# Block products read straight from the Gram matrix's PSUM bank, columns in natural order, all engine orders made anew

**Trace summary.** How to read it: one execution, slowest core, us unless ns; L and a number is a source line. 1 busy time by engine, 2 the same in 40 slices (tenths; PEclk the granted TensorE clock), 3 DMA queues, 4 the chain that set the end, 5 groups by cost and what they waited for, 6 DMA issues and landing times.

```text
span 235.1 us, 4380 instructions; the slowest of 8 cores (231.3 to 235.1 us)
## 1 busy us (share of the span) xinstructions
PE 192.7 (82%) x1430; PEld 137.8 (59%) x1430; DVE 184.4 (78%) x531; ACT 133.2 (57%) x305; POOL 82.1 (35%) x145
## 2 busy tenths in 40 slices
...
GB/s 126 262 290 258 18 176 100 93 139 150 153 36 45 1 47 120 103 33 169 60 65 1 3 102 33 83 8 1 92 21 72 0 0 3 1 3 0 89 92 45
DMA packets 32642, 18.18 MB, mean 77 GB/s; under 512 B 26924, under 2 KB 28780, under 8 KB 32620
## 3 DMA queue, kind: packets, MB, share of 16 engines
...
## 4 chain that ended last, share of the span: by engine, by line
DVE 37%; DMA 24%; PE 21%; issue 7%; SPq 6%; ACT 4%; DVEq 0%; POOL 0%; ACTq 0%
DVE blkt L354 9%; DMA U<-tri_d 6%; DVE blkU L357 6%; DVE cacc L1004 5%; DMA wt<-in_wa 5%; PE bank L623 5%; DVE xall L357 4%; DMA tri_d<-xall 3%; DMA wot<-in_wo 3%; DMA tri_d<-blkU 3%; DVE BP L1050 2%; DMA HX<-rows 2%; SPq L433 2%; PE bank L687 2%; PE bank L717 2%
## 5 line engine op out<-in xcount | busy, mean ns | idle before, releaser
L1004 DVE SCALAR_TENSOR_TENSOR cacc<-bank,cwt,cacc 128x256 f32<-128x256 f32 (+3 forms) x56 | 32.9, 591 | 5.9 <-ACT cacc L823 5.6
L551 PE MATMUL bank<-xnT,wt 128*128 128x259 f32 (+1 forms) x96 | 33.6, 488 | 3.0 <-DMA wt<-in_wa 2.1
L462 POOL TENSOR_TENSOR cacc<-cacc,last_tap 128x256 f32<-128x256 f32 x16 | 11.8, 736 | 66.6 <-DVE cacc L1004 66.5
L551 PEld LDWEIGHTS bank<-xnT,wt 128*128 128x128 f32 x96 | 18.5, 205 | 11.4 <-issue 6.7
L562 PE MATMUL bank<-wg,xnT 128*128 128x512 f32 x32 | 17.5, 677 | 1.1 <-DVE raws L1197 1.1
L484 POOL TENSOR_TENSOR fo<-fx,nhalf 128x8 f32<-128x8 f32 x4 | 6.6, 1643 | 32.5 <-DVE fx L1115 32.5
L357 DVE TENSOR_TENSOR blkU<-blkU,blkt 128x126 f32<-128x126 f32 (+22 forms) x46 | 14.8, 322 | 1.1
L623 PE MATMUL bank<-wot,outs 128*128 128x256 f32 x64 | 14.9, 381 | 0.8 <-DMA wot<-in_wo 0.8
L354 DVE TENSOR_TENSOR blkt<-blkU,blkB 128x126 f32<-128x126 f32 (+22 forms) x46 | 14.2, 310 | 1.2
L357 DVE TENSOR_TENSOR xall<-xall,blkt 128x126 f32<-128x126 f32 (+22 forms) x46 | 13.3, 289 | 1.1
L623 PEld LDWEIGHTS bank<-wot,outs 128*128 128x128 f32 x64 | 11.8, 190 | 3.5 <-issue 1.9
...
## 6 DMA issues: line engine op xcount, KB each, us to landing
...
```

The costliest lines, as they stand in the source:

```text
L462: pool.tensor_tensor(a, a, last_tap[t % 2][:, :], ALU.add).then_inc(C["tapped"].sem(n), 1)
L551: mm = pe.matmul(bank("P", t, n)[:, 0:SEQ - lo], wt[:, t, kk, :], xnT[:, kk, lo:SEQ], start=(kk == 0), stop=(kk == KD - 1))
L1004: dve.scalar_tensor_tensor(a, b, cwt[:, n, t, 3 - d:4 - d], a, ALU.mult, ALU.add).then_inc(C["conv"].sem(n), 1)
```

**Timings so far.**

- median of 3 runs: 236.84 us (236.51 to 241.07)
- profiled execution, own time: 236.87 us
- its span, slowest core: 235.1 us (cores 231.3 to 235.1)
- TensorE busy (matmuls): 192.7 us, 82%
- VectorE busy: 184.4 us, 78%
- ScalarE busy: 133.2 us, 57%
- GpSimd busy: 82.1 us, 35%
- chain that ended last, by engine: VectorE 37%, DMA 24%, TensorE 21%

**Reference program.**

```python
xn = _layernorm(x)
qkv = silu(causal_dwconv4(xn @ qkv_w.T))          # q: 16 heads, k, v: 4 heads of 128
k, v = repeat(k, 4), repeat(v, 4)
q, k = l2norm(q) * DK ** -0.5, l2norm(k)
alpha, beta = exp(log_sigmoid(xn @ gk_w.T) / 16), sigmoid(xn @ b_w.T)
def step(S, (q_t, k_t, v_t, a_t, b_t)):            # over 512 tokens
    S = S * a_t
    delta = (v_t - k_t @ S) * b_t
    S = S + outer(k_t, delta)
    return S, q_t @ S
o = rmsnorm(o) * out_norm_w * silu(xn @ g_w.T)
out = x + (o @ o_w.T) * silu(ffn(xn))
```

**Patch.** The stage `GR` of VectorE, which scaled and masked the Gram matrix into `gr`, is gone. `BB` is one instruction for each chunk: it reads the Gram matrix in its PSUM bank, multiplies by the scale and by the decays, and writes `BP` with its columns in natural order. The bank is held until the last `BB` of the group. The product is no longer multiplied by the strict triangle. In `Lc` each of the 16 matmuls with 64 rows and 64 columns of output becomes two with 32 and 32, since the blocks that it wants no longer lie side by side; `Le` reads other columns. The order lists of all engines and the assignment of PSUM banks are new; of these lists only the end of VectorE's and the list of the DMA queue are shown.

```diff
@@ -46,7 +46,6 @@
 C_END = C_ALL + (3 + HG) * P
 C_EYE = C_END
 C_DRAM = C_EYE + SEQ
-AT = (0, 3, 1, 2)
 STEPS = 31
 
 
@@ ORDER, the end of the lists @@
     dve="""
...
-        IV39.3 IV40.3 IV41.3 IV42.3 IV43.3 IV44.3 IV45.3 IV46.3 IV47.3 IV48.3 IV49.3 IV50.3 IV51.3 Ca4.3 IV52.3 IV53.3
-        IV54.3 IV55.3 IV56.3 IV57.3 IV58.3 Cb4.3 IV59.3 IV60.3 IV61.3 Ra3.1 Ra1.2 Ca5.3 QK1.1 Cb5.3 Rs2.1 SQ0.2 Rs3.1
-        Rd1.2 Lt.3 QK0.2 FN.1 Ra2.2 QK1.2 Ld0.3 Ld1.3 SQ1.2 FS0.1 FS1.1 Rd2.2 Rs2.2 QK0.3 QK1.3 Ra1.3 Ra3.2 SQ0.3
-        SQ1.3 Rd1.3 Rs3.2 Ra2.3 FN.2 FS0.2 Rd2.3 FS1.2 Rs2.3 Ra3.3 Rs3.3 FN.3 FS0.3 FS1.3 END.0""",
+        IV26.3 IV27.3 IV28.3 IV29.3 IV30.3 IV31.3 IV32.3 IV33.3 IV34.3 IV35.3 IV36.3 IV37.3 IV38.3 IV39.3 IV40.3
+        IV41.3 IV42.3 IV43.3 IV44.3 IV45.3 IV46.3 IV47.3 Rd2.1 IV48.3 IV49.3 IV50.3 IV51.3 IV52.3 IV53.3 IV54.3 IV55.3
+        IV56.3 IV57.3 IV58.3 IV59.3 IV60.3 IV61.3 Ca3.3 Cb3.3 Ra3.1 SQ0.2 Rs2.1 FS1.0 Ra1.2 QK0.2 Rs3.1 Lt.3 FN.1
+        Ca4.3 Rd1.2 QK1.2 Cb4.3 Ld0.3 Ld1.3 Ra2.2 FS0.1 Ca5.3 FS1.1 Cb5.3 Rd2.2 SQ1.2 Rs2.2 Ra1.3 Ra3.2 Rd1.3 Rs3.2
+        Ra2.3 FN.2 QK0.3 SQ0.3 FS0.2 Rd2.3 FS1.2 Ra3.3 QK1.3 Rs2.3 Rs3.3 SQ1.3 FN.3 FS0.3 FS1.3 END.0""",
     pool="""
...
     sp="""
-        Wk.1 Wq.1 Wo.0 Zst.0 Rows.0 EY.1 Wg.1 Rows.1 BO.0 BI.0 Wk.2 Wg.2 BO.1 BI.1 Rows.2 Wq.2 Wk.3 SI.0 PI.0 Wq.3
-        Wg.3 BO.2 EY.2 BI.2 SI.1 Rows.3 PI.1 EY.3 BO.3 BI.3 SI.2 PI.2 Wo.1 SI.3 PI.3 Wo.2 Wo.3""")
+        Wk.1 Zst.0 Rows.0 Wq.1 Rows.1 BO.0 BI.0 EY.1 Wk.2 Rows.2 BO.1 BI.1 Wg.1 Wq.2 SI.0 PI.0 Rows.3 Wk.3 EY.2 Wg.2
+        BO.2 BI.2 Wq.3 SI.1 Wo.0 PI.1 EY.3 Wg.3 BO.3 BI.3 SI.2 PI.2 SI.3 PI.3 Wo.1 Wo.2 Wo.3""")
 
...
@@ -147,7 +147,7 @@
 
 
 FREED = dict(
-    P=("conv", lambda j: taps(j)), G=("gate", lambda j: j + 1), GR=("gr", lambda j: 1), TV=("vn", lambda j: 1),
+    P=("conv", lambda j: taps(j)), G=("gate", lambda j: j + 1), GR=("bp", lambda j: NC), TV=("vn", lambda j: 1),
     TK=("nk", lambda j: 1), E=("e", lambda j: j + 1), SQ=("qs", lambda j: j + 1), QK=("pt", lambda j: j + 1),
     Rq=("ob", lambda j: j - NS + 1), OT=("ot", lambda j: j + 1), Lc=("xe32", lambda j: 2), Ld=("uc", lambda j: 2),
     Le=("xe64", lambda j: 2), Lf=("uf", lambda j: 2), Ra=("rr", lambda j: j), Rb=("ye", lambda j: j + 1),
@@ -225,7 +225,7 @@
         cwt = sb("cwt", [P, NG, 6, 4])
         cacc, last_tap = two("cacc", SEQ), two("last_tap", OWN)
         sq = sb("sq", [P, CW])
-        VT, gr = sb("VT", [P, SEQ]), sb("gr", [P, SEQ])
+        VT = sb("VT", [P, SEQ])
         X32, X64 = two("X32", CW), two("X64", CW)
         w3 = sb("w3", [P, FM, D])
         spare = [w3[:, 2 * j:2 * j + 2, :].rearrange("p m d -> p (m d)") for j in range(3)]
@@ -301,7 +301,7 @@
 
         C = {name: Count([sem(name)], per) for name, per in dict(
             proj=6, gp=NQ, raw=6, conv=14, tapped=4, silu=6, sq=NQ, sk=1, sqp=NQ, qs=NQ, nk=1, kn_=3, ks_=1, nq=1,
-            ku=1, tkp=1, kn=1, tvp=1, vn=1, grp=1, gr=1, ep=NC, e=NC, bp=NC, qkp=NQ, pt=NQ,
+            ku=1, tkp=1, kn=1, tvp=1, vn=1, grp=1, ep=NC, e=NC, bp=NC, qkp=NQ, pt=NQ,
             gate=NQ, tt=3, tc=1, x32=2, xe32=2, z32=2, u64=2, uc=2, x64=2, xe64=2, z64=2, uf=2,
             sr=NQ, fx=1, nf=1, fs=NQ, otp=NQ, ot=NQ, outp=NQ).items()}
 
@@ -394,7 +394,7 @@
                     wait(sp, C["bp"], n, NC)
                     wait(sp, C["dgr"], n - 1, 2)
                     for b in range(4):
-                        src = BP[p][32 * b:32 * b + 32, :].rearrange("p (u t) -> p u t", t=P)[:, :, 32 * AT[b]:32 * AT[b] + 32]
+                        src = BP[p][32 * b:32 * b + 32, :].rearrange("p (u t) -> p u t", t=P)[:, :, 32 * b:32 * b + 32]
                         dst = diag.rearrange("(b u) r t -> b r u t", b=4)[b]
                         sp.dma_start(dst, src).then_inc(C["dgw"].sem(n), 16)
 
@@ -640,8 +640,9 @@
                     to = halves(bank("Lc", 0, n))
                     for j in range(8):
                         for c in range(2):
-                            mm = pe.matmul(to[c][:, j], unit(BP[p], 8 * c + j, P, 64, P), unit(T32, 8 * c + j, 64, 0, 64),
-                                           start=True, stop=True)
+                            for m in range(2):
+                                mm = pe.matmul(to[c][32 * m:32 * m + 32, j, 32 * m:32 * m + 32], unit(BP[p], 8 * c + j, P, 64 * m + 32, 64 * m + 64),
+                                               unit(T32, 8 * c + j, 64, 32 * m, 32 * m + 32), start=True, stop=True)
                             if j == 7:
                                 mm.then_inc(C["x32"].sem(n), 1)
 
@@ -664,7 +665,7 @@
                     to = halves(bank("Le", 0, n))
                     for j in range(8):
                         for c in range(2):
-                            mm = pe.matmul(to[c][:, j], unit(BP[p], 8 * c + j, P, 32, 96), unit(T64, 8 * c + j, 64, 0, 64),
+                            mm = pe.matmul(to[c][:, j], unit(BP[p], 8 * c + j, P, 64, P), unit(T64, 8 * c + j, 64, 0, 64),
                                            start=True, stop=True)
                             if j == 7:
                                 mm.then_inc(C["x64"].sem(n), 1)
@@ -878,8 +879,8 @@
                     if n == 0:
                         act.wait_ge(s_init, INIT)
                     x, y = (t.rearrange("p (j m u) -> p j m u", j=8, m=2) for t in (bank("Lc", 0, n)[64 * c:64 * c + 64, :], X32[c][:, :]))
-                    act.mul(y[32:64, :, 0, :], x[32:64, :, 0, :], -1.0)
-                    act.mul(y[96:128, :, 1, :], x[0:32, :, 1, :], -1.0).then_inc(C["xe32"].sem(n), 1)
+                    act.mul(y[32:64, :, 0, :], x[0:32, :, 0, :], -1.0)
+                    act.mul(y[96:128, :, 1, :], x[32:64, :, 1, :], -1.0).then_inc(C["xe32"].sem(n), 1)
 
                 def ld(n, p, c):
                     wait(act, C["u64"], n, c + 1)
@@ -1009,15 +1010,6 @@
                     wait(dve, C["ku"], n - 1, 1)
                     dve.tensor_reduce(kx[:, :], bank("TK", 0, n)[:, :].rearrange("p (c t) -> p c t", c=NC), AX.X, ALU.add).then_inc(C["nk"].sem(n), 1)
 
-                def gram_cols(n, p, _):
-                    wait(dve, C["grp"], n, 1)
-                    wait(dve, C["kn_"], n, 2)
-                    wait(dve, C["bp"], n - 1, NC)
-                    for c in range(NC):
-                        last = dve.scalar_tensor_tensor(gr[:, c * P:(c + 1) * P], bank("GR", 0, n)[:, c * P:(c + 1) * P],
-                                                        rk2[n][:, c:c + 1], cs[:, C_STR:C_STR + P], ALU.mult, ALU.mult)
-                    last.then_inc(C["gr"].sem(n), 1)
-
                 def stats_q(n, p, i):
                     wait(dve, C["sq"], n, i + 1)
                     dve.tensor_reduce(qn[p][:, HG * i:HG * (i + 1)], heads(bank("SQ", i, n)), AX.X, ALU.add).then_inc(C["qs"].sem(n), 1)
@@ -1036,18 +1028,16 @@
 
                 def build_b(n, p, c):
                     wait(dve, C["e"], n, c + 1)
-                    wait(dve, C["gr"], n, 1)
+                    wait(dve, C["grp"], n, 1)
+                    wait(dve, C["kn_"], n, 2)
                     if n == 1 and c == 0:
                         dve.wait_ge(f_sum, 4)
                     wait(dve, C["x64"], n - 2, 2)
                     wait(dve, C["dgw"], n - 2, 4)
 
-                    def blocks(t):
-                        return t.rearrange("p h (b t) -> p h b t", b=4)
-                    b, pt = blocks(heads(BP[p], c)), blocks(heads(decays_at(n, c)))
-                    g = blocks(gr[:, c * P:(c + 1) * P].unsqueeze(1).to_broadcast([P, HG, P]))
-                    dve.tensor_tensor(b[:, :, 0:4:3, :], pt[:, :, 0:2, :], g[:, :, 0:2, :], ALU.mult)
-                    dve.tensor_tensor(b[:, :, 1:3, :], pt[:, :, 2:4, :], g[:, :, 2:4, :], ALU.mult).then_inc(C["bp"].sem(n), 1)
+                    g = bank("GR", 0, n)[:, c * P:(c + 1) * P].unsqueeze(1).to_broadcast([P, HG, P])
+                    dve.scalar_tensor_tensor(heads(BP[p], c), g, rk2[n][:, c:c + 1], heads(decays_at(n, c)),
+                                             ALU.mult, ALU.mult).then_inc(C["bp"].sem(n), 1)
 
                 def lt(n, p, _):
                     wait(dve, C["ur"], n, 4)
@@ -1216,7 +1206,7 @@
                     dve.tensor_scalar(X[t], X[t], mv[:, 2 * t:2 * t + 1], lnr[:, t:t + 1],
                                       ALU.subtract, ALU.mult).then_inc(s_ln, 1)
                 run("dve", dict(
-                    Ca=tap(1), Cb=tap(2), Cc=tap(3), SK=stats_k, GR=gram_cols, SQ=stats_q, QK=weigh,
+                    Ca=tap(1), Cb=tap(2), Cc=tap(3), SK=stats_k, SQ=stats_q, QK=weigh,
                     BB=build_b, Lt=lt, Ld=ld, Ra=ra, Rd=rd, Rs=rs, FN=out_factor, FS=gated, END=final, XT=copy_x,
                     Zlog=log_sigmoids, Zdec=decays, Zsplit=row_splits, Fth=thresholds, Ft=ternary, Fu=hidden,
                     IV=lambda n, p, k: invert_blocks(dve, n, p, k, blkt[1])))
```

More of the change, by code:

```diff
@@ L75 @@
     pe="""
[L76 to L85, removed]
@@ L86 @@
-    act="""
```

(48 more changed lines are left out.)

12 lines of the change are left out of this document (10 added, 2 removed).

**Forecast.** The prediction took VectorE's list of inversion steps to set the kernel's end. Gains of 8.5 us less costs of 2.2 us gave 6.3 us less, from 236.8 to 230.5 us, with a range of 225.5 to 236.0 us.

**Outcome.** Faster: a run takes 4.4% less time than it did.

The kernel after takes 226.45 us (median of 4 runs, 225.16 to 227.75); the kernel before took 236.91 us (4 runs, 236.51 to 241.07). The ratio is 0.9564, with a 95% interval of 0.9495 to 0.9634: 10.5 us less by the medians.

What follows compares the result with a forecast made beforehand.

Steps and rivals of the forecast that it cites:

- VectorE bounds the middle, and less work there shortens the kernel: From 30 to 175 us, VectorE busy 131.65 of 145 us; 7.5 us less work there, nearly all ahead of 175 us.
- the 16 instructions that made gr: On VectorE, removing the instructions that make gr was to take off 4.5 us of busy time.
- 16 products of 128x512 in place of 32 of 128x256: On VectorE, block products of about 15 us were to become 11.9 us at 746 ns each, counted as 3 us less.
- the matmuls of the merging stage Lc: On the last group's path, matmuls double in number; 1.20 us were to double, 1.2 us more, other groups hidden.
- two taps moved behind the inversion: In VectorE's list, two of the last group's taps now stand behind the inversion steps, about 1 us less.
- output products moved behind Lc: On TensorE at the end, the new order leaves some output products behind the last Lc, about 1 us more.
- a wait at the held Gram bank: In the middle, two new waits, there or at a DMA round trip, some 4 us each: about 238 us; no own chance.

**Why the prediction came out right in direction and small in size.**

The measured gain of 10.5 us (236.91 to 226.45 us, ratio 0.9564) has two causes, shown apart. With the new block products alone, in a kernel whose bank assignment lets them read the Gram bank without blocking anyone, the time fell by 6.1 us (ratio 0.9743, so 4.1 to 8.1 us). With the new order lists and banks alone, and the old products, it fell by 5.4 us (ratio 0.977, so 3.9 to 7.0 us). They nearly add up: 11.5 us against 10.5. The measured time lies in the forecast range of 225.5 to 236.0 us, 4 us below the 230.5 us that the sum gave. Nearly the whole of that sum was for the products; what the orders gave came on top.

**VectorE bounds the middle, and less work there shortens the kernel: right.** The forecast took 7.5 us off VectorE, 4.5 us for the 16 instructions that made gr, the scaled and masked Gram matrix, and 3 us for 16 products of 128x512 in place of 32 of 128x256. By their durations the old instructions were 16 x 343 ns = 5.5 us and 15.9 us of products, and the new ones are 16 x 742 ns = 11.9 us, 9.5 us less. The size of the new instruction was right (746 ns expected, from another reader of a bank with the same shape). Less 1.2 us for the matmuls of the merging stage Lc, this part of the sum was 6.3 us, and the products alone gave 6.1 us in time. That the two are so close is in part luck: the work fell by more than 7.5 us, Lc took less time and not more, and not all of it came through.

**The orders were worth nothing in the sum, 1 us for two taps moved behind the inversion against 1 us for output products moved behind Lc: this is the step that failed.** Alone they gave 5.4 us. (Four taps of the last group moved there, not two.) Three things go with the new orders: shorter inversion steps on VectorE, fewer other instructions among them, and a higher clock of TensorE. No run parts the three in full.

The steps first. VectorE has 184 of them, which the diff leaves as they were: their mean fell from 300 to 254 ns with the new orders, with either kind of product, and stayed at 300 to 308 ns under the old orders. A step of 128x108 takes 0.27 us when GpSimd is idle and 0.46 to 0.48 us beside GpSimd's steps. Under the old orders GpSimd inverted the second group from 64 to 81 us, in the middle of VectorE's inversion of the first, from 53 to 84 us; under the new ones VectorE has its first group done at 69 us, and GpSimd begins at 68 us, beside taps, which read one operand from PSUM. In VectorE's list 20 other stages, 12 of them taps, stood among the first group's inversion steps, and now 6 do, which is another reason why it ends earlier.

That the overlap with GpSimd costs time, and not only step length, was shown both ways. Useless work on GpSimd in the kernel after, beside VectorE's first inversion, brought steps of 0.43 to 0.45 us back and cost 4.1 us by the ratios, and 4.9 us between two cores that both had the full clock (226.5 against 221.6 us). In the kernel before, GpSimd's steps cut to one element took 6.9 us off, with a mean VectorE step of 286 ns. The rows of before had the sign of it: of the block products, which had both operands in SBUF, one group had a mean of 549 ns where 414 was undisturbed (its median is 419 ns; one of its eight took 1.26 us, beside a GpSimd instruction of 1.22 us). The forecast used this for the products and did not ask the same of the inversion steps, which are nearly six times as many and have two operands in SBUF as well.

The Trainium skill, "SBUF — State Buffer", section "Who interferes with whom", says that a VectorE instruction with two SBUF inputs contends with a GpSimd instruction that reads SBUF. The traces agree: the steps went from 0.27 to 0.46 us, while the product that takes the Gram matrix from PSUM kept its 0.74 us in the midst of GpSimd's added multiplications (at 52.0 us, between 47.7 and 56.7).

How long the wait is can be read where a short VectorE step meets a long GpSimd instruction. In the kernel before:

```profile
107.12 1.05 DVE L354 TENSOR_TENSOR blkt<-xall,c 128x30 f32<-128x30 f32 x1
108.75 0.17 DVE L357 TENSOR_TENSOR xall<-xall,blkt 128x30 f32<-128x30 f32 x1
...
107.08 1.04 POOL L496 TENSOR_TENSOR Kh<-Kn,wk 128x512 f32<-128x512 f32 x1 [0.61 <-PE bank L727]
```

A step of 0.17 us took 1.05 us and ended at 108.17 us, 0.05 us after GpSimd's instruction at 108.12. The step at 77.00 us began 0.09 us after a GpSimd step of 0.44 us and ended 0.13 us after it. So a VectorE step waits for what is left of the GpSimd instruction in progress. The Trainium skill, "SBUF — State Buffer", section "SBUF: two separate sides", calls the shared port pair an exclusive lock, under which the other engine waits for the whole instruction, and these rows agree. That a blocked step of 128x108 grows by 0.2 us and not by the full 0.44 us is no contradiction: part of its own 0.27 us passes during the wait, since only 0.13 us of it comes after GpSimd's end. What part that is, no row shows.

**Lc, the merging stage with twice the matmuls, was to cost 1.2 us on the path: wrong in sign.** On TensorE's timeline 64 matmuls of 32 columns into four groups of 32 rows took 0.76 us, 32 of 64 columns into two groups of 64 rows had taken 1.15 us. The forecast took the same price for each matmul, though each computes a quarter of the output.

**The tail was to grow by about 1 us by output products moved behind Lc: near enough in sum.** On core 0 it was 60.4 us from the end of the last inversion to the end, and is 61.8 us. That it is the output products that make the difference was not tested.

**The danger named for the other side, a wait at the held Gram bank, is real.** With the new products under the old bank assignment TensorE stood 4.7 us for that bank and VectorE 5.0 us behind it, and on the four cores of one die, at clocks of 0.954 to 0.970, the spans were 230.5 to 235.1 us, hardly less than before (232.8 to 235.1). The new orders and banks avoid it; six banks renamed were enough.

**What stays open is how much of the orders' gain is TensorE's clock.** In the profiled executions all eight cores have a mean granted clock of 0.959 to 0.978 before, and of 0.991 to 1.000 after. It is the orders that raise it, not the products: with the new orders and the old products the cores had 0.969 to 1.000, and with the new products under the old orders, banks free, 0.959 to 0.985. (GpSimd's short steps raise it in part too, to 0.970 to 0.992.) From 35 to 50 us six of eight cores were below full clock before (0.77 to 0.89), and from 80 to 95 us seven (0.89); with the new orders, with either kind of product, all eight had 1.00 in both stretches. On core 0, first before, then with the new orders and the old products:

```profile
80.00:95.00 15.00, 10.68 (x74) 7.98 (x73) 13.10 (x37) 9.29 (x18) 5.12 (x11) 0.89 0.44 88
```

```profile
80.00:95.00 15.00, 13.67 (x166) 9.44 (x165) 13.96 (x33) 10.29 (x24) 9.99 (x23) 1.00 0.31 79
```

Before, TensorE had stood idle for 3.56 us, up to 85.02 us; the clock was 0.70 from 85 to 88 us and 0.60 from 88 to 90 us. Low stretches cost time. Four gate matmuls took 3.33 us where the clock was 0.54, from 45 to 48 us, on the chain that ended last, after TensorE had waited 2.54 us, and 1.88 us a little later at 1.00:

```profile
44.95 3.33 PE L562 MATMUL bank<-wg,xnT 128*128 128x512 f32 x4
...
50.10 1.88 PE L562 MATMUL bank<-wg,xnT 128*128 128x512 f32 x4
```

The clock and span of every core in every run are on record, so cores of like clock can be compared. The table has the mean span in us, and the number of cores, over the runs of the change and of the experiments (dies with a core under 0.92 left out):

| mean clock of the core | before | new orders and banks, old products | new products, old orders, banks free | before, GpSimd's steps on one element | after | after, GpSimd kept busy |
|---|---|---|---|---|---|---|
| 0.970 to 0.979 | 232.1 (51) | 230.7 (2) | 228.7 (14) | 228.6 (8) | none | 230.0 (3) |
| 0.980 to 0.989 | 230.8 (4) | 229.7 (8) | 227.1 (6) | 226.3 (12) | 223.9 (6) | 227.1 (19) |
| 0.990 to 1.000 | none | 227.5 (21) | none | 225.7 (6) | 222.2 (26) | 226.1 (9) |

At like clock the new products keep 3.4 to 3.7 us of their gain, GpSimd's short steps 3.5 to 4.5 us, and the useless work on GpSimd costs 3.2 to 3.9 us, so none of these rests on the clock alone. The new orders keep only 1.1 to 1.4 us of the 4.6 us by which the mean span of all their cores fell (232.9 to 228.4); most of it goes along with the higher clock. This points to TensorE's clock as the larger part of what the orders give, and it does not show it: the comparison rests on few cores in some fields, it can't tell whether a core is late because its clock is low or has a low clock because its TensorE waited, and no run held the clock fixed.
